# Layer 0's full tiles of a three-layer cross network: products made ahead in their load buffer, their low parts formed by adding DMAs

## The chip, the cores and the metric

The kernel runs on one NeuronCore of a Trainium2 chip. The metric is device time in microseconds (us), the median of several runs. The engines are TensorE (PE, its weight loads PEld), VectorE (DVE), ScalarE (ACT), GpSimd (POOL) and SyncE (SP, which here only issues DMAs). They run side by side, each through its own list of instructions in order, and wait for each other by semaphores. PE writes its sums to PSUM; everything else lies in SBUF.

## What is computed

Input `x` has 512 batch rows, 39 fields and 16 columns `d`. A three-layer network works on each column alone:

```python
def _cin(x, Ws, bs):
    F0 = x.shape[1]
    h = x
    outs = []
    n = len(Ws)
    for i, (W, b) in enumerate(zip(Ws, bs)):
        L = W.shape[-1]
        Fk = h.shape[1]
        Wr = W.reshape(F0, Fk, L)
        z = jnp.einsum('bfd,bgd->bfgd', x, h)
        cur = jax.nn.relu(jnp.einsum('bfgd,fgl->bld', z, Wr) + b[None, :, None])
        if i != n - 1:
            h = cur[:, :L // 2]
            direct = cur[:, L // 2:]
        else:
            direct = cur
        outs.append(direct)
    return jnp.concatenate(outs, axis=1).sum(-1)
```

All widths `L` are 128. Layer 0 pairs 39 fields with 39; layers 1 and 2 pair the 39 fields with the 64 kept rows of the layer before. Everything is float32.

## The kernel before

**Tiles.** One chunk is one of the 16 columns `d`: 512 batch rows on the free axis. The pairs lie on the 128 partitions: a tile is 128 pairs by 512. Layer 0 has 7 tiles (symmetric pairs folded, the last one special), layers 1 and 2 have 20 each. Two tiles make a group; a layer's last odd tile is a group of its own. For a group VectorE multiplies the loaded `x` rows (`xb` for layers 1 and 2, `xr` for layer 0, both in SBUF) with the layer's other factor, which lies in PSUM (`h_in1`, `h_in2`; for layer 0 `x3p`, a copy of `x3`). TensorE then multiplies each tile with its 128x128 weights and adds into `acc[layer]`.

**Two ways to multiply.** A native tile is one float32 matmul with `wn`, which the trace records as two. A split tile uses the faster fp32r format three times: ScalarE rounds the product `z` to `zh` (L468), somebody forms the low part `zl = z - zh`, and TensorE adds `wh*zh`, `wl*zh` and `wh*zl` (L687). Tile 19 of layers 1 and 2 needs two terms, layer 0's last tile one. The table `MIX` (L47) says for each group who splits: `(v, p, n)` are tiles split by VectorE (L394; its product then lies in PSUM as `zv`), tiles split by GpSimd (L589), and native ones. VV is two by VectorE, PP two by GpSimd, PN one by GpSimd and one native, V1 layer 0's last tile.

**Order.** `STEPS` (L58) is the order in which VectorE, ScalarE, GpSimd and TensorE all walk through the groups of an iteration `i`. The text writes s0 to s23: s0 to s9 are layer 1 of chunk `i` (groups 0 to 7, 9, 8), s10 to s13 the last four groups of layer 2 of chunk `i-1`, s14 to s17 layer 0 of chunk `i+1`, s18 to s23 the first six groups of layer 2 of chunk `i`. Iteration -1 and the layers 1 and 2 of iteration 0 are native throughout, since the split weights aren't ready. Iterations 1 to 12 are a hardware loop, 13 to 16 are written out; 15 has no layer 0, 16 only s10 to s13.

**Who waits for whom.** Products go through a ring of 8 buffers, so a product waits until TensorE has used the group 8 earlier. VectorE makes step s, and then splits step s-1 if that is its own; for that split it waits until ScalarE has rounded s-1. In ScalarE's list stand, between the roundings: the ReLU of layer 1 (L478, two instructions that write `h_in2`, then L482), `LAG[1]` = 7 steps after s9 and so ahead of the rounding of s16; the copy of `x3` (L496) behind the rounding of s17; the ReLU of layer 2 (L489) ahead of s20; the ReLU of layer 0 (`h_in1`) ahead of s22. `h_in2` may be written only when VectorE has made s13, its last reader, and VectorE's s18 waits for it; s0 waits for `h_in1`. GpSimd adds two running sums (L596, L603) in each iteration. SyncE issues all DMAs in order, each behind the step that frees its buffer.

## Time and profile before

| | us |
|---|---|
| three runs | 567.93, 567.96, 568.71 (median 567.96) |
| the profiled execution's own time | 569.13 |
| span of its trace, first to last instruction | 567.3 |
| PE busy | 559.6 (99%) |
| VectorE busy | 534.4 (94%) |
| GpSimd busy | 515.7 (91%) |
| ScalarE busy | 389.5 (69%) |
| DMA: share of the 16 engines' span | 57.6% |

Busy shares are means over the whole span with its start and its end. Matmuls overlap and their ends are modelled, so TensorE can read as busy in a stretch in which it waits a few tenths; the distance from one matmul's start to the next is the safer number. In a timeline a record's duration overlaps the next one's by some 0.1 us, so an instruction's cost in a full queue is the distance of starts, which the text calls its pitch. The granted TensorE clock is 1.0, its higher level of 2.4 GHz, throughout.

### The profile page before, as it was taken

How to read it: one execution, taken by the hardware profiler on the slowest of the kernel's cores; microseconds unless marked ns; L12 is line 12 of the kernel's file. 1: busy time of each engine (PE TensorE's matmuls, PEld its weight loads, DVE VectorE, ACT ScalarE, POOL GpSimd, SP SyncE). 2: the span in 40 equal slices, each digit the busy share in tenths (PEclk: the TensorE clock that was granted, in tenths of full speed). 3: DMA queues.
4: the chain of work that ended last, by engine and by line, in shares of the span. 5: the costliest groups of instructions: out<-in, count | busy, mean ns of one | idle time of the engine just before them, and what ended most of it. 6: DMA issues, size and time to landing. Idle time of an engine off the chain costs nothing.

```text
span 567.3 us, 7654 instructions
## 1 busy us (share of the span) xinstructions
PE 559.6 (99%) x2013; PEld 374.8 (66%) x2013; DVE 534.4 (94%) x484; ACT 389.5 (69%) x517; POOL 515.7 (91%) x336
## 2 busy tenths in 40 slices
PE   8999999999999999999999999999999999999997
PEld 3445676767666676776766667676676766666665
DVE  4679999999999999999999999999999999999984
ACT  2354786967769676776967768586776967667562
POOL 2287999999999999999999999999999999999984
PEclk9999999999999999999999999999999999999999
DMA  8995991937739185581937639194672918540001
GB/s 316 425 412 219 422 420 60 348 143 248 270 99 355 64 316 202 195 317 70 325 128 281 236 134 341 50 339 172 226 290 81 362 76 285 215 149 0 1 2 37
DMA packets 21103, 122.41 MB, mean 216 GB/s; under 512 B 2400, under 2 KB 3552, under 8 KB 8928
## 3 DMA queue, kind: packets, MB, share of 16 engines
q1 hardware_dynamic: 21088, 122.24, 57.6%
q8 instruction: 6, 0.10, 0.1%
q14 instruction: 9, 0.07, 0.0%
HBM read 121.70 MB, written 0.52 MB: 215 GB/s over the span
## 4 chain that ended last, share of the span: by engine, by line
PE 85%; DMA 5%; POOL 3%; issue 3%; ACT 2%; DVE 1%; SPq 0%; POOLq 0%; ACTq 0%; DVEq 0%
PE acc L689 85%; DMA xr<-in_xr_rows 5%; POOL zl L589 2%; POOL wl L576 1%; DVE z L381 1%; ACT zh L468 1%; ACT h_in L478 0%; POOL sum L603 0%; DVE zv L381 0%; ACT direct L482 0%; DVE sum L440 0%; ACT x3p L496 0%; POOL wh L570 0%; PE acc L727 0%; SPq L312 0%
## 5 line engine op out<-in xcount | busy, mean ns | idle before, releaser
L589 POOL TENSOR_TENSOR zl<-z,zh 128x512 fp32r<-128x512 f32 (+1 forms) x273 | 461.4, 1726 | 21.7 <-ACT zh L468 21.5
L381 DVE TENSOR_TENSOR z<-xb,h_in 128x1024 f32<-128x1024 f32 x259 | 306.2, 1215 | 11.8 <-issue 5.5
L468 ACT ACTIVATE zh<-z 128x512 fp32r<-128x512 f32 (+1 forms) x273 | 216.5, 798 | 109.3 <-DVE z L381 93.6
L689 PE MATMUL acc<-zh,wh 128*128 128x512 f32 x546 | 283.2, 523 | 1.5 <-POOL zl L589 1.2
L689 PE MATMUL acc<-zl,wh 128*128 128x512 f32 x531 | 209.2, 394 | 0.0
L689 PE MATMUL acc<-zh,wl 128*128 128x512 f32 x500 | 196.9, 394 | 0.0
L689 PE MATMUL acc<-z,wn 128*128 128x512 f32 x334 | 170.3, 591 | 0.0
L689 PEld LDWEIGHTS acc<-zh,wh 128*128 128x128 f32 x546 | 102.6, 188 | 69.9 <-issue 39.8
L689 PEld LDWEIGHTS acc<-zh,wl 128*128 128x128 f32 x500 | 94.1, 188 | 53.7 <-issue 40.6
L689 PEld LDWEIGHTS acc<-zl,wh 128*128 128x128 f32 x531 | 99.6, 188 | 22.9
L468 ACT ACTIVATE zh<-zv 128x1024 fp32r<-128x1024 f32 (+1 forms) x91 | 87.2, 958 | 38.6 <-DVE zv L381 36.4
L394 DVE TENSOR_TENSOR zl<-zv,zh 128x1024 fp32r<-128x1024 f32 x76 | 93.1, 1225 | 0.5
L381 DVE TENSOR_TENSOR zv<-xb,h_in 128x1024 f32<-128x1024 f32 x61 | 74.7, 1224 | 0.0
L689 PEld LDWEIGHTS acc<-z,wn 128*128 128x128 f32 x334 | 62.7, 188 | 13.9
L381 DVE TENSOR_TENSOR z<-xr,x3p 128x1024 f32<-128x1024 f32 (+1 forms) x34 | 40.7, 1199 | 3.8 <-DMA xr<-in_xr_rows 3.7
L478 ACT ACTIVATE h_in<-acc,bias 64x512 f32<-64x512 f32 x62 | 40.2, 649 | 1.7 <-PE acc L689 0.5
L689 PE MATMUL acc<-z,xb 128*128 128x512 f32 (+2 forms) x78 | 35.1, 601 | 1.5 <-DVE xb L416 1.2
L576 POOL TENSOR_TENSOR wl<-xb,wh 128x128 fp32r<-128x128 f32 (+1 forms) x23 | 12.5, 578 | 22.0 <-ACT wh L456 21.8
L381 DVE TENSOR_TENSOR zv<-xr,x3p 128x1024 f32<-128x1024 f32 (+1 forms) x30 | 28.7, 957 | 0.1
L689 PEld LDWEIGHTS acc<-z,xb 128*128 128x128 f32 (+2 forms) x78 | 14.2, 189 | 21.7 <-issue 19.7
L482 ACT ACTIVATE direct<-acc,bias 64x512 f32<-64x512 f32 x30 | 20.6, 687 | 0.8
L603 POOL TENSOR_TENSOR sum<-sum,direct 128x512 f32<-128x512 f32 x15 | 19.5, 1299 | 0.0
(36 smaller groups left out, 84.9 us busy)
## 6 DMA issues: line engine op xcount, KB each, us to landing
xb<-in_x_rows SPq DMA_DIRECT2D x80, 1024.0 KB, 6.3
xr<-in_xr_rows SPq DMA_DIRECT2D x15, 1024.0 KB, 5.4
xr<-in_xr_rows SPq DMA_DIRECT2D x16, 768.0 KB, 4.6
x<-in_x_rows SPq DMA_DIRECT2D x16, 256.0 KB, 3.2
xb<-in_w SPq DMA_DIRECT2D x2, 768.0 KB, 12.3
xr<-in_xr_rows SPq DMA_DIRECT2D x2, 512.0 KB, 5.4
xb<-in_w SPq DMA_DIRECT2D x2, 512.0 KB, 10.5
xb<-in_w0a SPq DMA_DIRECT2D x1, 448.0 KB, 5.3
```

Source lines behind the costliest of these rows:

```text
L381: dve.tensor_tensor(to, xs[0:rw, t0:t0 + n, :], h[layer][0:rw, :].unsqueeze(1).to_broadcast([rw, n, B]), ALU.mult).then_inc(z_made, 1)
L394: dve.tensor_tensor(zl[0:rw, slot, :, :], zv[0:rw, :, :], zh[0:rw, zh_at(slot):zh_at(slot) + 2, :].bitcast(F32), ALU.subtract).then_inc(ve ...
L468: act.activation(zh[0:rw, zh_at(slot):zh_at(slot) + k, :], src, ACT.Copy).then_inc(zh_ready, 1)
L478: act.activation(h[layer + 1][half * H:(half + 1) * H, :], acc[layer][0:H, :], ACT.Relu, bias=bias[0:H, layer:layer + 1]).then_inc(h_ready ...
L482: act.activation(direct, acc[layer][H:L, :], ACT.Relu, bias=bias[H:L, layer:layer + 1]).then_inc(acc_read[layer], 1)
L576: pool.tensor_tensor(wl[:, at:at + many, :], stage[:, s0:s0 + many, :], wh[:, at:at + many, :].bitcast(F32), ALU.subtract).then_inc(w_spli ...
L589: pool.tensor_tensor(zl[0:rw, slot, 0:p, :], z[0:rw, slot, 0:p, :], hi.bitcast(F32), ALU.subtract).then_inc(pool_split, 1)
L603: pool.tensor_tensor(sum01[:], sum01[:], direct01[:], ALU.add).then_inc(added01, 1)
L689: mm = pe.matmul(into[:], w, zz, start=first and k == order[0] and m == 0, stop=last and k == order[-1] and m == len(terms) - 1)
```

## The change

- **Layer 0's three full groups leave the ring and the order of steps** (from iteration 1 on; s14, s15 and s16 no longer occur). VectorE multiplies group k in place in its load buffer `xr` (`make_early`), group 0 after s19 of the iteration before, group 1 after s1, group 2 after s10. ScalarE rounds the product twice, directly behind its rounding of the same step (`round_early`): to `zh_early`, and with scale -1 to `zl_early`. GpSimd issues a DMA after s21, s2 and s11 that adds the product to `zl_early` (`add_early`), which leaves the low part. TensorE uses the groups after s4, after s12 and before s17. All six tiles are split ones, with weights of their own.
- **The mix of layers 1 and 2.** Layer 1's group 7 (s7) goes from PN to VN: one tile split by VectorE, one native, so its product is made by two instructions. Group 8 (s9 in layer 1, s13 in layer 2) goes from PN to PP in both. An iteration so has 8 native tiles in place of 11, and none in layer 0.
- **Ring of seven**, 21 steps an iteration, and `LAG[1]` of 9: the ReLU of layer 1 now stands ahead of s18's rounding.
- **Start.** Layer 0 of iteration 0 is native too; the first two loads of `xb[1]`, which holds the staged weights, wait for TensorE's s17 of iteration 0 in place of that of iteration -1. SyncE loads `xr` by group and waits for the adding DMAs before it loads over their source.

```diff
-RING = 8
-
-LAG = {0: 5, 1: 7, 2: 7}
+RING = 7
+
+LAG = {0: 5, 1: 9, 2: 7}
 Q = P // 4
 
 
 
-VV, PP, PN, V1 = (2, 0, 0), (0, 2, 0), (0, 1, 1), (1, 0, 0)
-PS = PP
-MIX = {0: [VV, PN, PP, V1],
-       1: [VV, PN, PP, PN, VV, PN, PP, PN, PN, PS],
-       2: [PP, PN, VV, PN, PP, PN, VV, PN, PN, PS]}
+VV, PP, PN, VN, V1 = (2, 0, 0), (0, 2, 0), (0, 1, 1), (1, 0, 1), (1, 0, 0)
+PS, EARLY = PP, None
+MIX = {0: [EARLY, EARLY, EARLY, V1],
+       1: [VV, PN, PP, PN, VV, PN, PP, VN, PP, PS],
+       2: [PP, PN, VV, PN, PP, PN, VV, PN, PP, PS]}
...
+EARLY_GROUPS = 3
+EARLY_TILES = EARLY_GROUPS * GROUP
+IN_RING = [s for s, (layer, g, _) in enumerate(STEPS) if MIX[layer][g] is not EARLY]
+assert len(IN_RING) % RING == 0
...
+MADE_AFTER = {19: 0, 1: 1, 10: 2}
+ADDED_AFTER = {21: 0, 2: 1, 11: 2}
+USED_AT = {4: 0, 12: 1, 17: 2}
...
+def early_of(i, k, made):
+
+    return EARLY_GROUPS * (i if made and k == 0 else i - 1) + k
...
+def early_buffer(par, k, made):
+
+    return par if (k == 1 or (made and k == 0)) else 1 - par
...
+def early_count(i, par, k):
+
+
+    return (early_of(i, k, False) - early_buffer(par, k, False)) // 2 + 1
+
+
+def early_due(i, k, made):
+
+    if not isinstance(i, int):
+        return True
+    return 0 <= i <= D - 3 if made and k == 0 else 1 <= i <= D - 2
...
     if not isinstance(i, int):
-        return list(range(len(STEPS)))
-    return [s for s, (_, _, off) in enumerate(STEPS) if 0 <= i + off < D]
+        return IN_RING
+    return [s for s, (_, _, off) in enumerate(STEPS) if 0 <= i + off < D and (i < 1 or s in IN_RING)]
...
 def from_stage(i, s):
 
-    return isinstance(i, int) and (i < 0 or (i == 0 and STEPS[s][0] > 0))
+    return isinstance(i, int) and i < 1
...
-        zh = sb("zh", [P, RING // 2 * 3, B], F32R)
+        zh = sb("zh", [P, RING * GROUP, B], F32R)
+        zh_early = sb("zh_early", [P, 2, GROUP, B], F32R)
+        zl_early = sb("zl_early", [P, 2, GROUP, B], F32R)
+        wh_early = sb("wh_early", [P, EARLY_TILES, L], F32R)
+        wl_early = sb("wl_early", [P, EARLY_TILES, L], F32R)
...
+            def load_shifted(chunk, g):
+                t0, t1 = GROUP * g, GROUP * g + tiles_of(0, g)
+                sp.dma_start(xr[:, t0:t1, :], xr_rows[chunk, :, t0:t1, :]).then_inc(xr_in[g], 16)
+
+            def early_landed(i, k, par):
+                sp.wait_ge(early_in[early_buffer(par, k, False)], 16 * early_count(i, par, k))
...
+                if first:
+                    for g in range(4):
+                        sp.wait_ge(z_made, groups_over(0, STEP[0, g]))
+                        load_shifted(2, g)
                 for q in range(x_loads):
+                    if q == 3 and not (first or last):
+                        early_landed(i, 0, par)
+                        load_shifted(i + 2, 0)
...
+                    if first and q < 3:
                         sp.wait_ge(w_split[0], W_PARTS[0])
-                        sp.wait_ge(group_used, groups_over(-1, C_LAST))
-                    elif first and q < 3:
                         sp.wait_ge(w_split[1], W_PARTS[1])
-                        sp.wait_ge(group_used, groups_over(0, A_LAST))
+                        sp.wait_ge(group_used, groups_over(0, C_LAST if q < 2 else A_LAST))
...
-                if not last:
-                    for q in range(2):
-                        sp.wait_ge(z_made, groups_over(i, STEP[0, XLOAD * q + 1]))
-                        load_shifted(i + 2, q)
+                if not (first or last):
+                    early_landed(i, 1, par)
+                    load_shifted(i + 2, 1)
+                    sp.wait_ge(z_made, groups_over(i, C_LAST))
+                    load_shifted(i + 2, 3)
+                    early_landed(i, 2, par)
+                    load_shifted(i + 2, 2)
...
                         dve.wait_ge(h_ready[layer], 2 * (i + 1))
+                t0 = GROUP * g
+                xs = xr if layer == 0 else xb[(par + off) % 2]
                 if v:
                     if not (isinstance(i, int) and vect_over(i, s) == 1):
                         dve.wait_ge(vect_split, vect_over(i, s) - 1)
-                    to = zv[0:rw, 0:n, :]
-                else:
+                    made = dve.tensor_tensor(zv[0:rw, 0:v, :], xs[0:rw, t0:t0 + v, :],
+                                             h[layer][0:rw, :].unsqueeze(1).to_broadcast([rw, v, B]), ALU.mult)
+                if v < n:
                     if not (isinstance(i, int) and over <= RING):
                         dve.wait_ge(group_used, over - RING)
-                    to = z[0:rw, slot, 0:n, :]
-                t0 = GROUP * g
-                xs = xr if layer == 0 else xb[(par + off) % 2]
-                dve.tensor_tensor(to, xs[0:rw, t0:t0 + n, :], h[layer][0:rw, :].unsqueeze(1).to_broadcast([rw, n, B]),
-                                  ALU.mult).then_inc(z_made, 1)
+                    made = dve.tensor_tensor(z[0:rw, slot, v:n, :], xs[0:rw, t0 + v:t0 + n, :],
+                                             h[layer][0:rw, :].unsqueeze(1).to_broadcast([rw, n - v, B]), ALU.mult)
+                made.then_inc(z_made, 1)
...
+            def make_early(i, k):
+
+                d = i + 2 if k == 0 else i + 1
+                pair = xr[:, GROUP * k:GROUP * (k + 1), :]
+                dve.wait_ge(xr_in[k], 16 * (d + 1))
+                if k == 0:
+                    dve.wait_ge(x3_ready, d + 1)
+                dve.tensor_tensor(pair, pair, h[0][:].unsqueeze(1).to_broadcast([P, GROUP, B]),
+                                  ALU.mult).then_inc(early_made, 1)
...
             def split(i, s):
 
                 rw, slot = P, slot_of(i, s)
+                v = mix(i, s)[0]
...
                     make(i, s, par)
                     if waiting is not None:
                         split(i, waiting)
+                    if s in MADE_AFTER and early_due(i, MADE_AFTER[s], True):
+                        make_early(i, MADE_AFTER[s])
                     waiting = s if mix(i, s)[0] else None
...
+            def round_early(i, k, par):
+
+                n, at = early_of(i, k, True), early_buffer(par, k, True)
+                pair = xr[:, GROUP * k:GROUP * (k + 1), :]
+                if not (isinstance(n, int) and n < 2):
+                    act.wait_ge(early_used, n - 1)
+                act.wait_ge(early_made, n + 1)
+                act.activation(zh_early[:, at, :, :], pair, ACT.Copy).then_inc(early_rounded, 1)
+                act.activation(zl_early[:, at, :, :], pair, ACT.Copy, scale=-1.0).then_inc(early_rounded, 1)
...
                     if s == C_LAST + LAG[0] and not (number and i > D - 2):
                         relu_out(0, i, groups_over(i, A_LAST), groups_over(i, C_LAST), direct01[0:H, :])
                     round_products(i, s)
+                    if s in MADE_AFTER and early_due(i, MADE_AFTER[s], True):
+                        round_early(i, MADE_AFTER[s], par)
...
-            round_weights(0, range(4))
-            for layer, t in NATIVE:
-                if layer == 0:
-                    act.activation(wn[:, NATIVE[0, t], :], stage[:, stage_at(0, t), :], ACT.Copy).then_inc(w0_native, 1)
+            whole = stage[:, stage_at(0, 0):stage_at(0, EARLY_TILES), :]
+            act.activation(wh_early[:], whole, ACT.Copy).then_inc(w_rounded, 1)
+            round_weights(0, (3,))
...
+            def split_early_weights():
+
+                pool.wait_ge(w_rounded, W0_ROUNDED)
+                at, t = SPLIT[0, EARLY_TILES], stage_at(0, EARLY_TILES)
+                pool.tensor_tensor(wl_early[:], stage[:, stage_at(0, 0):t, :], wh_early[:].bitcast(F32),
+                                   ALU.subtract).then_inc(w_split[0], 1)
+                pool.wait_ge(w_split[0], 1)
+                pool.tensor_tensor(wh[2 * Q:3 * Q, at, :], stage[2 * Q:3 * Q, t, :], wh[2 * Q:3 * Q, at, :].bitcast(F32),
+                                   ALU.subtract).then_inc(w_split[0], 1)
+                pool.wait_ge(w_split[0], 2)
...
+            def add_early(i, k, par):
+
+                at = early_buffer(par, k, True)
+                pool.dma_start(zl_early[:, at, :, :].bitcast(F32), xr[:, GROUP * k:GROUP * (k + 1), :],
+                               accum_op=ALU.add).then_inc(early_in[at], 16)
...
+            def iteration(i, par):
                 number = isinstance(i, int)
                 for s in steps_of(i):
+                    due = s in ADDED_AFTER and early_due(i, ADDED_AFTER[s], True)
+                    if due:
+                        pool.wait_ge(early_rounded, 2 * early_of(i, ADDED_AFTER[s], True) + 2)
                     split_products(i, s)
+                    if due:
+                        add_early(i, ADDED_AFTER[s], par)
                     if s == 1 and not (number and i < 1):
                         add_first(i - 1)
...
+            def early_group(i, k, par):
+
+                at = early_buffer(par, k, False)
+                if k == 0:
+                    pe.wait_ge(acc_read[0], i + 1)
+                pe.wait_ge(early_rounded, 2 * early_of(i, k, False) + 2)
+                pe.wait_ge(early_in[at], 16 * early_count(i, par, k))
+                for m in range(GROUP):
+                    t, hi = GROUP * k + m, zh_early[:, at, m, :]
+                    pe.matmul(acc[0][:], wh_early[:, t, :], hi, start=t == 0, stop=False)
+                    pe.matmul(acc[0][:], wl_early[:, t, :], hi, start=False, stop=False)
+                    mm = pe.matmul(acc[0][:], wh_early[:, t, :], zl_early[:, at, m, :], start=False, stop=False)
+                mm.then_inc(early_used, 1)
+
+            def iteration(i, par):
                 for s in steps_of(i):
+                    if s == C_LAST and early_due(i, USED_AT[s], False):
+                        early_group(i, USED_AT[s], par)
                     group(i, s)
+                    if s in USED_AT and s != C_LAST and early_due(i, USED_AT[s], False):
+                        early_group(i, USED_AT[s], par)
...
-    nc = bacc.Bacc("TRN2", target_bir_lowering=False, num_devices=1)
+    nc = bacc.Bacc("TRN2", target_bir_lowering=False, num_devices=1, dynamic_dma_scratch_size=2048)
```

In ScalarE's list of a loop iteration before, the two instructions that write `h_in2` stand two roundings ahead of the one of s18; the rows are the roundings of s14 and s15, the ReLU, the roundings of s16 and s17, the copy of `x3`, the rounding of s18:

```order
L468 ACTIVATE zh<-zv 128x1024 [waits z_made]
...
L468 ACTIVATE zh<-z 128x512 [waits z_made]
...
L478 ACTIVATE h_in2<-acc1,bias 64x512 [waits z_made,added01]
L478 ACTIVATE h_in2<-acc1,bias 64x512
L482 ACTIVATE direct01<-acc1,bias 64x512
...
L468 ACTIVATE zh<-z 128x1024 [waits z_made]
...
L468 ACTIVATE zh<-zv 128x512 [waits z_made]
L493 ISA
L496 ACTIVATE x3p<-x3 128x512 [waits z_made,x3_in]
...
L468 ACTIVATE zh<-z 128x1024 [waits z_made]
```

Changed, the ReLU comes behind the rounding of s17 and the copy of `x3`, directly ahead of s18's rounding.

The same stretch of ScalarE's list now, from the rounding of s13 to that of s20; the early pair is layer 0's group 0 of the next iteration:

```order
L525 ACTIVATE zh<-z 128x1024 [waits z_made]
L523 REGISTER_ALU [waits group_used]
L525 ACTIVATE zh<-zv 128x512 [waits z_made]
L560 ISA
L563 ACTIVATE x3p<-x3 128x512 [waits z_made,x3_in]
L541 REGISTER_ALU [waits group_used]
L545 ACTIVATE h_in2<-acc1,bias 64x512 [waits z_made,added01]
...
L534 ACTIVATE zh_early<-xr 128x1024 [waits early_made]
L535 ACTIVATE zl_early<-xr 128x1024
L556 ACTIVATE direct2<-acc2,bias 128x512 [waits added2,group_used]
L523 REGISTER_ALU [waits group_used]
L525 ACTIVATE zh<-zv 128x1024 [waits z_made]
```

Between the roundings of s19 and s20 two early roundings and the ReLU of layer 2 now stand.

In VectorE's list before, three makes of layer 0 and a split stand between s13 and s17; the rows are s15, the split of s14, s16, s17 and s18:

```order
L381 TENSOR_TENSOR z<-xr,x3p 128x1024 [waits group_used]
L394 TENSOR_TENSOR zl<-zv,zh 128x1024 [waits zh_ready]
L377 REGISTER_ALU [waits xr_in1]
L381 TENSOR_TENSOR z<-xr,x3p 128x1024 [waits group_used]
L373 REGISTER_ALU [waits xr_in1]
L381 TENSOR_TENSOR zv<-xr,x3p 128x512 [waits vect_split]
L377 REGISTER_ALU [waits h2_ready,x_in1_0]
L381 TENSOR_TENSOR z<-xb1,h_in2 128x1024 [waits group_used]
```

And now, from s13 over s17 to s18, the split of s17, s19 and the early make:

```order
L424 TENSOR_TENSOR z<-xb0,h_in2 128x1024 [waits group_used]
L418 REGISTER_ALU [waits xr_in3]
L419 TENSOR_TENSOR zv<-xr,x3p 128x512 [waits vect_split]
L423 REGISTER_ALU [waits h2_ready,x_in1_0]
L424 TENSOR_TENSOR z<-xb1,h_in2 128x1024 [waits group_used]
L443 REGISTER_ALU
L446 TENSOR_TENSOR zh<-zv,zh 32x512 [waits zh_ready]
L423 REGISTER_ALU [waits x_in1_0]
L424 TENSOR_TENSOR z<-xb1,h_in2 128x1024 [waits group_used]
L432 ISA
L435 TENSOR_TENSOR xr<-xr,x3p 128x1024 [waits x3_ready,xr_in0]
```

Between s13, the last reader of `h_in2`, and s18, which waits for the new one, only the half-wide s17 is left.

## Rows read from the trace of the kernel before

**Rows 1.** Busy time in one steady stretch; columns by engine, then clock, DMA share, GB/s
```profile
310.00:345.00 35.00, 35.00 (x132) 24.46 (x131) 34.52 (x32) 26.04 (x34) 34.12 (x21) 1.00 0.60 222
```

**Rows 2.** Waits from 100 to 480 us: total us, times, longest
```profile
PEld acc L689 <- POOL zl L589: 10.4, 35, 0.4
DVE zh L391 <- ACT zh L468: 5.0, 12, 0.4
```

**Rows 3.** Timeline of VectorE, steady: start us, duration; idle before it in brackets
```profile
305.04 1.22 DVE L394 TENSOR_TENSOR zl<-zv,zh 128x1024 fp32r<-128x1024 f32 x1
306.18 1.21 DVE L381 TENSOR_TENSOR z<-xr,x3p 128x1024 f32<-128x1024 f32 x1
307.30 0.69 DVE L381 TENSOR_TENSOR zv<-xr,x3p 128x512 f32<-128x512 f32 x1
307.90 1.22 DVE L381 TENSOR_TENSOR z<-xb,h_in 128x1024 f32<-128x1024 f32 x1
309.54 0.68 DVE L391 TENSOR_TENSOR zh<-zv,zh 32x512 fp32r<-32x512 f32 x1 [0.42 <-ACT zh L468]
310.25 1.22 DVE L381 TENSOR_TENSOR z<-xb,h_in 128x1024 f32<-128x1024 f32 x1
...
312.52 1.21 DVE L381 TENSOR_TENSOR z<-xb,h_in 128x1024 f32<-128x1024 f32 x1
313.71 1.23 DVE L394 TENSOR_TENSOR zl<-zv,zh 128x1024 fp32r<-128x1024 f32 x1
```

**Rows 4.** The small split of s17, one an iteration: whole trace, then 60 to 110 us
```profile
L391 DVE TENSOR_TENSOR zh<-zv,zh x15: 682/683/686, 40.3 to 512.9; 32x512 fp32r<-32x512 f32 x15
L391 DVE TENSOR_TENSOR zh<-zv,zh x2: 682/682/683, 72.9 to 106.7; 32x512 fp32r<-32x512 f32 x2
```

**Rows 5.** Timeline of TensorE, steady: a PN group, then a PP group, then the next
```profile
302.34 1.02 PE L689 MATMUL acc<-z,wn 128*128 128x512 f32 x2
...
303.90 0.40 PE L689 MATMUL acc<-zh,wh 128*128 128x512 f32 x1
...
305.27 1.02 PE L689 MATMUL acc<-z,wn 128*128 128x512 f32 x2
```

**Rows 6.** GpSimd's low parts by shape: busy us, mean ns; idle before
```profile
L589 POOL TENSOR_TENSOR zl<-z,zh 128x1024 fp32r<-128x1024 f32 x106 | 254.1, 2404 | 18.2 <-ACT zh L468 18.0
L589 POOL TENSOR_TENSOR zl<-z,zh 128x512 fp32r<-128x512 f32 x167 | 212.8, 1295 | 3.5 <-ACT zh L468 3.5
```

**Rows 7.** Timeline of iteration 0, s17 to s18, VectorE and ScalarE
```profile
35.50 0.69 DVE L381 TENSOR_TENSOR zv<-xr,x3p 128x512 f32<-128x512 f32 x1
35.67 1.06 ACT L468 ACTIVATE zh<-z 128x1024 fp32r<-128x1024 f32 x1 [1.75 <-DVE z L381]
36.64 0.58 ACT L468 ACTIVATE zh<-zv 128x512 fp32r<-128x512 f32 x1
37.12 0.60 ACT L496 ACTIVATE x3p<-x 128x512 f32<-128x512 f32 x1
37.64 1.32 ACT L478 ACTIVATE h_in<-acc,bias 64x512 f32<-64x512 f32 x2
39.04 1.22 DVE L381 TENSOR_TENSOR z<-xb,h_in 128x1024 f32<-128x1024 f32 x1 [2.86 <-issue]
```

**Rows 8.** Timeline of ScalarE, steady: the ReLU of layer 2, the rounding of s20
```profile
312.04 0.68 ACT L489 ACTIVATE direct<-acc,bias 128x512 f32<-128x512 f32 x1
312.65 1.03 ACT L468 ACTIVATE zh<-zv 128x1024 fp32r<-128x1024 f32 x1
```

**Rows 9.** SyncE's issues of the `xr` loads: ns min/median/max; then us to landing
```profile
L267 SPq DMA_DIRECT2D xr<-in_xr_rows x31: 328/333/518, 3.1 to 477.3; - x31
...
DMA to landing us min/median/max: 4.2/5.3/20.0
```

**Rows 10.** VectorE's s0 of iteration 1
```profile
46.67 1.23 DVE L381 TENSOR_TENSOR zv<-xb,h_in 128x1024 f32<-128x1024 f32 x1
```

120 lines of the change are left out of this document (52 added, 68 removed).

## The prediction, made before the changed kernel ran

> **What bounds the kernel now.** The page's busy shares put TensorE first, so I went on to a steady stretch, and there four engines are nearly equal: in 35 us VectorE is busy for 34.52 and GpSimd for 34.12, beside a TensorE that reads as always busy [rows 1]. What decides is who waits. From 100 to 480 us VectorE waits for nothing but ScalarE's rounding ahead of the small split of s17, 12 times for 0.42 us, while TensorE's weight loads wait 35 times for GpSimd's low parts [rows 2]. VectorE so sets the pace; the others follow it within some microseconds. Its small split comes once an iteration, at 72.9 us in iteration 1 and at 512.9 in iteration 14 [rows 4]: 440.0 / 13 = 33.85 us a period, of which 33.43 are work and 0.42 the wait.
>
> TensorE's own need checks this. A native tile and a split one take 303.90 - 302.34 = 1.56 us, the next six terms 1.37 [rows 5]: 0.228 a term, 0.69 a split tile, 0.87 a native one. Counted from `MIX`, an iteration has 104 terms and 11 native tiles: 23.7 + 9.6 = 33.3 us. So TensorE is second by half a microsecond, and a change that speeds it up alone gains that half at the most.
>
> **VectorE's work.** Its pitches, start to start [rows 3]: a full make 1.13 (two in 2.27 from 310.25 to 312.52), a half make 0.60, a make followed by a split 1.19, a full split 1.14, the small split 0.71. The change takes away layer 0's full split, 1.19 + 1.14 - 1.13 = 1.20 us. It adds the VN group: two half makes for a full one, 1.20 - 1.13 = 0.07, and a half split, 0.06 + 0.60 = 0.66. The three early makes are of the old size, with one operand in SBUF and one in PSUM as before; I give them the old price (in place, a shape no row shows, between the 1.13 of a make and the 1.14 of a split). Sum: 33.43 - 1.20 + 0.73 = 32.96 us.
>
> **TensorE's work.** 113 terms and 8 native tiles: 25.8 + 7.0 = 32.8 us, 0.5 less. **GpSimd's.** Full subtractions go from 7 to 8, half ones from 11 to 7, two sums stay: 8 x 2.40 + 9 x 1.30 = 30.9 us [rows 6], and three DMA issues at x each. No row shows an issue by GpSimd. Bounds: the 0.33 of one of SyncE's [rows 9], and 2.40, GpSimd's longest instruction. With x = 1 it is 33.9 us. The Trainium skill (DMA: Bandwidth & Descriptors, "SWDGE vs HWDGE vs iDMA" and "Latency and other measured facts") says that GpSimd's own cores compute the descriptors of a DMA which it issues, with about 1 us to the first byte; by that, as an estimate, three issues are 3 us and GpSimd again stays under the period below. **ScalarE's.** Six early roundings come in, layer 0's three roundings go, two half ones grow to full: 12 full and 12 half ones become 18 and 9, 6 x 1.06 - 3 x 0.58 = +4.6 us [rows 7] on an engine that has 9 us free in 35 [rows 1]. So by sums alone all would fit in 33 us. The price lies in the order.
>
> **The first wait, for `h_in2`.** VectorE's s18 needs `h_in2`, which may not be written before VectorE's s13 is done. Before, s14 to s17 and a split lay between. Now only s17 does, 0.60 us, and ScalarE has in front of the ReLU the rounding of a step just made, the rounding of s17 and the copy of `x3`. This very order of ScalarE's list stands once in the old trace, in iteration 0, whose ReLU is late too [rows 7]: s17 starts at 35.50, the roundings follow at 35.67 and 36.64, the copy at 37.12, the ReLU at 37.64, and s18 starts at 39.04. That is 3.54 us after s17 in place of 0.60: **a wait of 2.94 us in each iteration**. Nothing covers it, since VectorE has no slack and its list is in order. Lower bound: the ReLU directly behind s13, with 1.4 us to s18 [rows 7], leaves 0.9. Upper bound: if ScalarE comes late to s13's rounding or TensorE late to s9, a rounding more, 4.0. I take 2.94, the row with the same list. The old 0.42 ahead of the small split goes, since the rounding of s17 now comes ahead of the ReLU.
>
> **The second wait, at the split of s20.** After s19 VectorE makes group 0 early at e, then s20 and s21, and wants to split s20 at e + 1.13 + 1.13 + 1.19 = e + 3.45. ScalarE needs the early product, done 1.22 after e and seen 0.03 later; then come two early roundings of 0.97 each (36.64 - 35.67) [rows 7], the ReLU of layer 2 (312.65 - 312.04 = 0.61) and the rounding of s20 to the start of its split (313.71 - 312.65 = 1.06) [rows 3, 8]. That is e + 4.86. **A wait of 1.41 us**, between 1.2 and, if ScalarE is behind when e ends, 2.5. The same sum for the other two early groups: behind s1 the wait at the split of s4 is 0.1 (after the early pair ScalarE has two roundings to catch up with), behind s10 none, as s10 is rounded ahead of the pair.
>
> **The rest, hidden.** A product made early and its adding DMA have long ways: group 0 is added about 14 us after s17 and used after s4 of the next iteration, 10 us on; group 1 has as much. The short one is group 2: added behind GpSimd's s11, about when VectorE is at s17, and needed ahead of TensorE's s17, which may be about 11 us later before the ReLU of layer 0 makes VectorE's s0 late. A load of that size lands in 4.2 to 20.0 us, 5.3 in the middle [rows 9]; an adding one isn't shown, so I take 5.3 and hold it hidden. SyncE waits for these landings with its `xb` loads behind; they have an iteration's time. The ring of seven costs nothing while VectorE is the pace and TensorE follows three to four groups behind. TensorE's new idle time, 37.4 - 32.8 = 4.6 us, is in pieces; the clock stays at 2.4 GHz in every row shown.
>
> **The sum.** Period 32.96 + 2.94 + 1.41 + 0.1 = 37.41, against 33.85: +3.56, times 13 (from s17 of iteration 1 to that of 14) = **+46.3 us**. Before that, s0 to s17 of iteration 1 took 72.9 - 2.24 - 46.67 = 24.0 us [rows 3, 4, 10]; now it is 15 makes, three full splits and the VN group, 22.5: -1.5. After it, iteration 14 has the first wait and no early group 0: from s17 to the split of s20 it takes 3.54 + 1.19 + 0.71 + 2.26 + 1.19 = 8.9 for 6.4, +2.5. Start: layer 0 of iteration 0 is native, 7 x 0.87 for 4.5 us, and the first load of `xb[1]` waits for it; seven makes of VectorE (7.9 us) cover its 5.3 us and the ReLU. Between 0 and +2; I take +0.5. Iterations 15 and 16: +0.7 for VectorE, -0.5 for TensorE, taken as nothing. Sum +47.8. The profiled execution took 569.13 in all, so 616.9 for such a one; it lay 1.2 above the median of 567.96, so **616 us**, slower by 8.5%.
>
> **Rivals.**
> 1. *Only the first wait.* If ScalarE got through the early pair sooner, the period is 36.0: 13 x 2.15 - 1.5 + 2.5 + 0.5 gives 597 (590 to 604). Against it: the pair's length is the row's.
> 2. *Only the second.* If s18 found `h_in2` ready, 34.5: about 575 (570 to 590). Against it: rows 7 show the wait with this list.
> 3. *GpSimd or the DMAs become the bound.* GpSimd's sum passes 37.4 from x = 2.2; at x = 3 it is 39.9 and the time 13 x 2.5 more, 648. An adding DMA of over 11 us does the same through the ReLU of layer 0: at 12.5, 13 x 1.5 more, 636. So 630 to 660. For it: GpSimd's queue also holds what the issue waits for, and the loads show 20.0 once, in the crowded start.
> 4. *Faster.* If both waits stayed under 33.85 - 32.96 = 0.9 us together, VectorE's 33.0 would set the pace: 13 x -0.85 less 1.5 gives 556. It needs a ScalarE that stands ready at s13 and at the early product with nothing in front; its list says otherwise. This would be the gain that the sums of work promise.
> 5. *No change*: the waits happen to eat just the 0.9. Nothing points there.
>
> **How the numbers follow.** Forecast 604 to 630: 0.70 (its waits between 2.5 + 1.2 and 4.0 + 1.5). Rival 1 0.08, rival 2 0.06, rival 3 0.10, rival 4 0.04, no change 0.02. The range 595 to 640 holds the forecast, most of rival 1 and a part of rival 3, over 8 in 10. A measurement of this kernel can tell about 0.2% from no change; by that, faster 0.04, same 0.02, slower 0.94.
>
> **What the changed profile would show.** In the waits VectorE's make of s18 should wait for the ReLU of layer 1 some 2.9 us, 14 times, and its full split for ScalarE some 1.4 us, 13 times; the small split should no longer wait. Its small splits should stand 37.4 us apart. TensorE's busy time should fall under 95% and its idle time be put down to GpSimd's and VectorE's low parts, not to the early groups' DMA. ScalarE should have some 4.6 us more work an iteration. The prediction is wrong if VectorE hardly waits, if GpSimd is busy without gaps, or if TensorE waits for the adding DMA.

## The result, and the profile after

The changed kernel takes 620.51 us (620.33 to 621.21, 4 runs), the kernel before 568.34 in the same session: a ratio of 1.0917, 95% interval 1.0898 to 1.0936. The profiled execution has a span of 618.7 us, against 567.3 before: 51.4 us more. In the page's list of busy times TensorE stands at 91%; the last line is the adding DMA, with its median time to landing:

```profile
PE 560.2 (91%) x2054; PEld 382.9 (62%) x2054; DVE 526.6 (85%) x498; ACT 439.2 (71%) x552; POOL 514.2 (83%) x331
...
zl_early<-xr POOLq DMA_DIRECT2D x42, 512.0 KB, 6.8
```

The same 35 us as in [rows 1] show no engine that is always busy:

```profile
310.00:345.00 35.00, 31.23 (x122) 22.34 (x121) 30.46 (x30) 26.26 (x32) 30.70 (x18) 1.00 0.71 217
```

In the view of the waits, from 100 to 520 us, the line on the small split of [rows 2] is gone. Two lines for VectorE stand there, and one for TensorE that the sum had no term for:

```profile
POOL zl L664 <- ACT zh L525: 50.5, 33, 2.5
...
DVE z L424 <- ACT h_in L545: 33.4, 11, 3.0
...
PE acc L772 <- ACT direct L556: 18.5, 11, 1.7
DVE zl L449 <- ACT zh L525: 15.8, 11, 1.4
```

VectorE's timeline answers to [rows 3], with s17 at 332.93, s18 at 336.66, the early product at 339.77 and the split of s20 at 344.68:

```profile
332.93 0.69 DVE L419 TENSOR_TENSOR zv<-xr,x3p 128x512 f32<-128x512 f32 x1
336.66 1.22 DVE L424 TENSOR_TENSOR z<-xb,h_in 128x1024 f32<-128x1024 f32 x1 [3.04 <-ACT h_in L545]
337.91 0.68 DVE L446 TENSOR_TENSOR zh<-zv,zh 32x512 fp32r<-32x512 f32 x1
338.63 1.22 DVE L424 TENSOR_TENSOR z<-xb,h_in 128x1024 f32<-128x1024 f32 x1
339.77 1.21 DVE L435 TENSOR_TENSOR xr<-xr,x3p 128x1024 f32<-128x1024 f32 x1
...
344.68 1.22 DVE L449 TENSOR_TENSOR zl<-zv,zh 128x1024 fp32r<-128x1024 f32 x1 [1.44 <-ACT zh L525]
```

ScalarE's timeline beside it has the rounding of s17, the copy and the ReLU in the order of [rows 7], then the early pair (L534, L535) and the ReLU of layer 2 ahead of the rounding of s20:

```profile
334.01 0.58 ACT L525 ACTIVATE zh<-zv 128x512 fp32r<-128x512 f32 x1
334.62 0.60 ACT L563 ACTIVATE x3p<-x 128x512 f32<-128x512 f32 x1
335.16 1.31 ACT L545 ACTIVATE h_in<-acc,bias 64x512 f32<-64x512 f32 x2
...
341.01 1.06 ACT L534 ACTIVATE zh_early<-xr 128x1024 fp32r<-128x1024 f32 x1 [0.50 <-DVE xr L435]
341.98 1.04 ACT L535 ACTIVATE zl_early<-xr 128x1024 fp32r<-128x1024 f32 x1
343.05 0.69 ACT L556 ACTIVATE direct<-acc,bias 128x512 f32<-128x512 f32 x1
343.63 1.02 ACT L525 ACTIVATE zh<-zv 128x1024 fp32r<-128x1024 f32 x1
```

The small splits, which [rows 4] show 33.85 us apart, are now (562.2 - 75.9) / 13 = 37.41 us apart in the mean:

```profile
L446 DVE TENSOR_TENSOR zh<-zv,zh x14: 683/683/685, 75.9 to 562.2; 32x512 fp32r<-32x512 f32 x14
```

The granted clock is 1.00 throughout this stretch, but not at the start. In iteration 1 TensorE waits 2.31 us for a low part, and behind that hole the clock falls to its 1.2 GHz level for some 3.5 us (the windows with columns as in [rows 1]):

```profile
57.66 0.57 PE L772 MATMUL acc<-zh,wh 128*128 128x512 f32 x1 [2.31 <-POOL zl L664]
...
58.00:60.00 2.00, 2.00 (x6) 1.58 (x5) 2.00 (x2) 0.49 (x1) 2.00 (x3) 0.50 0.98 402
60.00:62.00 2.00, 2.00 (x5) 1.06 (x5) 2.00 (x4) 1.66 (x2) 1.65 (x2) 0.66 1.06 421
```

VectorE has no wait from there to s17 at 70.91, so this fall doesn't lengthen the start.

### The profile page after: what moved, and what is told of

Its sections match the earlier page's. It is cut to its first block, busy times and chain, and to the rows that moved or that the text cites. A ratio compares the mean times of both kernels' runs of the same rounds, so it can differ in the third digit from the quotient of the medians.

```text
span 618.7 us, 7901 instructions
## 1 busy us (share of the span) xinstructions
PE 560.2 (91%) x2054; PEld 382.9 (62%) x2054; DVE 526.6 (85%) x498; ACT 439.2 (71%) x552; POOL 514.2 (83%) x331
## 4 chain that ended last, share of the span: by engine, by line
PE 35%; issue 22%; DVE 20%; ACT 12%; POOL 6%; DMA 4%; DVEq 1%; POOLq 0%; ACTq 0%; SPq 0%
PE acc L772 30%; DVE z L424 9%; POOL zl L664 6%; ACT zh L525 6%; DVE xr L435 5%; DVE zv L419 4%; ACT h_in L545 2%; DMA xb<-in_x_rows 2%; ACT zl_early L535 2%; PE acc L801 2%; DMA zl_early<-xr 2%; DVE zh L446 1%; ACT x3p L563 1%; PE acc L785 1%; PE acc L786 1%
## 5 line engine op out<-in xcount | busy, mean ns | idle before, releaser
L664 POOL TENSOR_TENSOR zl<-z,zh 128x1024 fp32r<-128x1024 f32 (+1 forms) x228 | 433.7, 2036 | 67.7 <-ACT zh L525 67.6
L424 DVE TENSOR_TENSOR z<-xb,h_in 128x1024 f32<-128x1024 f32 (+1 forms) x259 | 300.8, 1185 | 54.5 <-ACT h_in L545 36.5
L525 ACT ACTIVATE zh<-z 128x1024 fp32r<-128x1024 f32 (+1 forms) x228 | 193.1, 858 | 91.5 <-DVE z L424 86.3
L772 PE MATMUL acc<-z,wn 128*128 128x512 f32 x242 | 124.0, 593 | 0.0
L772 PEld LDWEIGHTS acc<-zh,wl 128*128 128x128 f32 x456 | 86.0, 189 | 39.2 <-issue 26.2
L449 DVE TENSOR_TENSOR zl<-zv,zh 128x1024 fp32r<-128x1024 f32 (+1 forms) x76 | 85.0, 1118 | 19.8 <-ACT zh L525 19.6
L525 ACT ACTIVATE zh<-zv 128x512 fp32r<-128x512 f32 (+1 forms) x90 | 79.7, 886 | 16.5 <-DVE zv L419 13.3
L419 DVE TENSOR_TENSOR zv<-xb,h_in 128x1024 f32<-128x1024 f32 (+1 forms) x76 | 85.0, 1118 | 3.2 <-DMA xb<-in_x_rows 3.2
L534 ACT ACTIVATE zh_early<-xr 128x1024 fp32r<-128x1024 f32 x42 | 44.7, 1063 | 31.7 <-DVE xr L435 30.2
L435 DVE TENSOR_TENSOR xr<-xr,x3p 128x1024 f32<-128x1024 f32 x42 | 51.0, 1214 | 0.0
L535 ACT ACTIVATE zl_early<-xr 128x1024 fp32r<-128x1024 f32 x42 | 43.8, 1042 | 0.0
```

What stands on the lines that cost most here:

```text
L419: made = dve.tensor_tensor(zv[0:rw, 0:v, :], xs[0:rw, t0:t0 + v, :], h[layer][0:rw, :].unsqueeze(1).to_broadcast([rw, v, B]), ALU.mult)
L424: made = dve.tensor_tensor(z[0:rw, slot, v:n, :], xs[0:rw, t0 + v:t0 + n, :], h[layer][0:rw, :].unsqueeze(1).to_broadcast([rw, n - v, B]), ...
L435: dve.tensor_tensor(pair, pair, h[0][:].unsqueeze(1).to_broadcast([P, GROUP, B]), ALU.mult).then_inc(early_made, 1)
L449: dve.tensor_tensor(zl[0:rw, slot, 0:v, :], zv[0:rw, 0:v, :], zh[0:rw, zh_at(slot):zh_at(slot) + v, :].bitcast(F32), ALU.subtract).then_in ...
L525: act.activation(zh[0:rw, zh_at(slot):zh_at(slot) + k, :], src, ACT.Copy).then_inc(zh_ready, 1)
L534: act.activation(zh_early[:, at, :, :], pair, ACT.Copy).then_inc(early_rounded, 1)
```

## The experiments

The theory was: VectorE sets the pace, and two waits, made by where ScalarE's ReLU and the early pair stand in its list, take more than the saved work. Rivals: GpSimd and the added DMAs; TensorE; or one cause that shows as two waits. "Period" is the mean distance of VectorE's small splits.

**1. The lag alone, in the kernel before.**

```diff
-LAG = {0: 5, 1: 7, 2: 7}
+LAG = {0: 5, 1: 9, 2: 7}
```

> The kernel before, with one number changed: the lag of layer 1's ReLU from 7 to 9, so that ScalarE writes h_in2 ahead of step 18's rounding, behind the rounding of step 17 and the copy of x3, instead of ahead of step 16. Nothing else of the change is in it. Theory (the wait for h_in2 is made by where that ReLU stands on ScalarE): VectorE's step 18 waits 2.9 to 3.1 us in each of iterations 1 to 14, the wait of 0.4 us at the small split behind it goes, the period rises from 33.85 to about 36.4, and the kernel takes about 603 us (598 to 608). Rival (the loss comes from VectorE's three steps being gone between 13 and 17, or from the added DMAs, and the lag is harmless): the time stays within 570.

Measured: 607.09 us, ratio 1.0685 (1.0668 to 1.0703), a period of 36.6. Its VectorE has, with s17 at 326.01,

```profile
329.73 1.22 DVE L381 TENSOR_TENSOR z<-xb,h_in 128x1024 f32<-128x1024 f32 x1 [3.03 <-ACT h_in L478]
```

One number costs 38.7 us in the kernel before, where the whole change costs 52.2, with no early tile and no added DMA, and with s14 to s16 still between s13 and s18. The wait is as expected; the period grew by 2.8 and not 2.6, of which 0.1 is a new wait at the split of s20; the rest isn't placed.

**2. The ReLU one step earlier, in the changed kernel.** `LAG[1]` 8 for 9: ahead of s17's rounding.

> The changed kernel with the lag of layer 1's ReLU at 8: it stands ahead of step 17's rounding instead of behind it and the copy. Theory: ScalarE writes h_in2 some 1.2 us earlier (r17 0.58 and the copy 0.60 are then behind it), but it can still not begin before VectorE has made step 13, and only step 17 stands between 13 and 18, so that the wait does not go: 3.04 falls to about 1.8, the small split then waits about 0.1, the period is 36.2, and the kernel takes about 604 us (600 to 610). Rival (ScalarE's place of the ReLU is all there is to the wait): the wait goes to under 0.5 and the time to about 585. Rival (PE or GpSimd bounds the changed kernel): 618 to 621.

Measured: 605.79 us, ratio 1.0663 (1.0646 to 1.0681), period 36.29. The wait is 2.03 us at its longest and doesn't go; the expected 1.8 was a little low. So 1.0 of the 3.04 came from the rounding of s17 and the copy. The other 2.0 aren't the distance of s13 to s18 alone, since the rounding of s13 still stands ahead of the ReLU. With s17 at 361.07 and s18 at 363.79, ScalarE has

```profile
360.05 2.19 ACT L525 ACTIVATE zh<-z 128x1024 fp32r<-128x1024 f32 x2 [0.86 <-DVE z L424]
362.27 1.33 ACT L545 ACTIVATE h_in<-acc,bias 64x512 f32<-64x512 f32 x2
```

A ReLU ahead of that rounding would leave 0.9 us by the prediction's own lower bound, an estimate from [rows 7]. That place was never run, so how the 2.0 divide between the rounding and the distance isn't shown. The second wait stays, 1.3 us.

**3. The adding DMAs taken out.** The low part is left without its product, as the expectation says.

```diff
-                pool.dma_start(zl_early[:, at, :, :].bitcast(F32), xr[:, GROUP * k:GROUP * (k + 1), :],
-                               accum_op=ALU.add).then_inc(early_in[at], 16)
+                pool.memset(zl_early[0:1, at, 0, 0:1].bitcast(F32), 0.0).then_inc(early_in[at], 16)
```

> The changed kernel with its adding DMAs taken out: GpSimd writes one element of the low part instead, and raises the same semaphore (this leaves the addition of the product out of the low parts of layer 0's early tiles). Theory (the DMAs and their issue by GpSimd, 0.90 us each, are off the path): within 2 us of the changed kernel, 618 to 622 us, period 37.4. The GpSimd subtractions, 2569 ns for the double tile in the changed kernel, go back towards 2404 if the DMA or its issue lengthens them. Rival (GpSimd is late because of the issues, and passes this on): 3 x 0.90 less per iteration, about 583 us.

Measured: 619.08 us, ratio 1.0896 (1.0878 to 1.0914), period 37.4 with VectorE's two waits unchanged. GpSimd and the DMAs are off the path; that rival is out. But they do something to GpSimd. The rows by shape, 100 to 520 us, of the changed kernel:

```profile
L664 POOL TENSOR_TENSOR zl<-z,zh 128x1024 fp32r<-128x1024 f32 x91 | 225.2, 2596 | 22.7 <-ACT zh L525 22.7
L664 POOL TENSOR_TENSOR zl<-z,zh 128x512 fp32r<-128x512 f32 x78 | 105.7, 1438 | 27.8 <-ACT zh L525 27.8
L670 POOL DMA_DIRECT2D zl_early<-xr x34 | 30.7, 902 | 0.0
```

and without the DMAs:

```profile
L664 POOL TENSOR_TENSOR zl<-z,zh 128x1024 fp32r<-128x1024 f32 x91 | 217.0, 2401 | 41.9 <-ACT zh L525 41.4
L664 POOL TENSOR_TENSOR zl<-z,zh 128x512 fp32r<-128x512 f32 x78 | 99.8, 1292 | 35.7 <-ACT zh L525 35.7
```

The record of an issue is 0.90 us, and with the issues in, the records of the subtractions are 8% and 11% longer; without, they are those of [rows 6]. But these are durations, and GpSimd's pitch tells another story. With the DMAs, an issue and the two full subtractions behind it start at

```profile
332.37 0.99 POOL L670 DMA_DIRECT2D zl_early<-xr  x1
333.07 2.71 POOL L664 TENSOR_TENSOR zl<-z,zh 128x1024 fp32r<-128x1024 f32 x1
335.43 2.71 POOL L664 TENSOR_TENSOR zl<-z,zh 128x1024 fp32r<-128x1024 f32 x1
```

and without, the same two start at 331.55 and 333.92, 2.40 and 2.39 us long. From start to start it is 2.36 us with and 2.37 without: GpSimd does as many subtractions in a full queue as before, and each only ends 0.3 us later behind its start. An issue itself holds the queue for 0.62 to 0.70 us, not for the 0.90 of its record.

**4. The early pair of group 0 behind s22.**

```diff
-MADE_AFTER = {19: 0, 1: 1, 10: 2}
-ADDED_AFTER = {21: 0, 2: 1, 11: 2}
+MADE_AFTER = {22: 0, 1: 1, 10: 2}
+ADDED_AFTER = {23: 0, 2: 1, 11: 2}
```

> The changed kernel with the early pair of group 0 made behind step 22 instead of 19, and its adding DMA behind the low part of step 23 instead of 21. Theory (the second wait is the early pair's two roundings of 1.06 and 1.04 us standing ahead of step 20's rounding): the wait of 1.44 us at the full split of step 20 falls to 0.3 or less, no other takes its place, the period is 36.2 to 36.3, and the kernel takes about 605 us (601 to 610). Rival (ScalarE's extra work is late wherever it stands, and the wait moves to the splits of steps 0 and 4): 617 to 621.

Measured: 628.38 us (626.80 to 630.26), ratio 1.1049 (1.1026 to 1.1072). A miss by 23 us and on the wrong side, of the rival too. The mean granted clock is 0.961, where the changed kernel has 0.996. One stretch of two microseconds a line, from its windows, shows where (columns as in [rows 1]):

```profile
360.00:362.00 2.00, 1.56 (x5) 0.59 (x4) 2.00 (x2) 2.00 (x3) 0.27 (x2) 1.00 0.33 64
362.00:364.00 2.00, 0.00 (x0) 0.00 (x0) 2.00 (x3) 1.80 (x3) 2.00 (x1) 1.00 0.75 199
364.00:366.00 2.00, 1.80 (x4) 1.49 (x5) 2.00 (x3) 0.41 (x1) 2.00 (x4) 0.53 0.49 127
366.00:368.00 2.00, 2.00 (x6) 1.18 (x4) 2.00 (x4) 1.33 (x3) 2.00 (x3) 0.62 1.04 199
```

and TensorE's timeline there:

```profile
361.17 0.40 PE L772 MATMUL acc<-zl,wh 128*128 128x512 f32 x1
364.20 0.79 PE L772 MATMUL acc<-zh,wh 128*128 128x512 f32 x1 [2.63 <-POOL zl L664]
364.79 0.63 PE L772 MATMUL acc<-zh,wl 128*128 128x512 f32 x1
365.21 0.63 PE L772 MATMUL acc<-zl,wh 128*128 128x512 f32 x1
```

TensorE waits 2.63 us for one low part, GpSimd's of step 2, which waits for a rounding behind ScalarE's next early pair. Behind that hole the granted clock is 0.53, the 1.2 GHz level, and the terms come 0.43 us apart in place of 0.23. In the changed kernel a steady iteration has three holes, 1.68 us at TensorE's first matmul of layer 2 (the wait for `direct`), 1.07 at the low part of step 22 and 1.04 at this one, and the windows there read 1.00. With the first of them gone TensorE is earlier, and its idle time falls together into one hole.

**5. The same, with the hole filled.** Were it the idleness, more work would make it faster.

```diff
                     elif k == 0:
+                        if s == 2 and early_due(i, 0, False):
+                            pe.wait_ge(acc_read[0], i + 1)
+                            for _ in range(10):
+                                pe.matmul(acc[0][:], wh_early[:, 0, :], wh_early[:, 0:4, :].rearrange("p t l -> p (t l)"),
+                                          start=True, stop=True)
                         pe.wait_ge(pool_split, pool_over(i, s))
```

> The version with the early pair of group 0 behind step 22, and ten more matmuls on constant weights, into the accumulator of layer 0 while nothing is in it, ahead of TensorE's wait for the low part of step 2 in iterations 1 to 14: about 2.3 us of work in the hole of 2.6 us that this version has there. They add nothing to the result. Theory (the granted clock of 0.5 behind that hole comes from TensorE's idleness in it, and the slow matmuls make h_in2 late in the next steps): the clock stays at 1.0, the period falls from 38.1 to 36.9 (its one period with little of the drop), and the kernel takes about 614 us (611 to 617), faster with more work on TensorE. Rival (the clock falls for another reason, such as the total of TensorE's work, or the drop costs nothing as TensorE waits again later): 627 us or more.

Measured: 610.82 us, ratio 1.0754 (1.0736 to 1.0772), clock 0.999: the theory's way, a little more of it than its 611 to 617. 140 matmuls more, which compute nothing that is used, take 17.6 us away. The hole has become

```profile
349.81 2.23 PE L756 MATMUL acc<-wh_early 128*128 128x512 f32 x9
352.42 0.50 PE L777 MATMUL acc<-zh,wh 128*128 128x512 f32 x1 [0.38 <-POOL zl L664]
352.75 0.39 PE L777 MATMUL acc<-zh,wl 128*128 128x512 f32 x1
352.98 0.40 PE L777 MATMUL acc<-zl,wh 128*128 128x512 f32 x1
```

and the period is 36.5 from the second on (36.6 in the mean of all thirteen). VectorE's waits are now nearly what experiment 4 had expected of them: 3.0 for `h_in2`, and at two of its full splits 0.3 us each at most, 5.3 in all over eleven iterations:

```profile
DVE z L424 <- ACT h_in L545: 33.4, 11, 3.0
...
DVE zl L449 <- ACT zh L525: 5.3, 22, 0.3
```

So the second wait is the pair's place, and it was the clock that hid this in experiment 4: in that kernel ScalarE's `direct` waited 13.4 us in 11 times for TensorE, and the rounding of s20 behind it.

**6. The pair behind s20.** `MADE_AFTER = {20: 0, ...}`, nothing else.

> The changed kernel with the early pair of group 0 made, and rounded, behind step 20 instead of 19: ScalarE then has step 20's rounding ahead of the pair's two (1.06 and 1.04 us), and the ReLU of layer 2 ahead of both. Theory (the second wait is the pair standing ahead of step 20's rounding, and where that pair goes must leave the ReLU of layer 0 and TensorE's next pair in time, which step 22 didn't): VectorE's wait of 1.44 us and TensorE's of 1.7 us for acc2 both go, the granted clock stays at 1.0, the period is 36.0 to 36.2, the kernel takes about 602 us (599 to 606). Rival (any other place moves the wait or opens a hole on TensorE, as step 22 did): 615 us or more.

Measured: 614.40 us, ratio 1.0807 (1.0789 to 1.0825): nearly the rival's. The single periods, from the starts of the small splits, are of two kinds, six of 36.4 to 36.7 and seven of 37.2 to 37.3. The windows from split to split give the clock of each (columns as in [rows 1]); four of the thirteen:

```profile
148.82:185.32 36.50, 33.96 (x127) 24.54 (x126) 32.83 (x31) 28.33 (x35) 32.88 (x21) 0.95 0.78 241
185.32:222.50 37.18, 34.72 (x131) 25.01 (x130) 32.92 (x32) 28.32 (x36) 32.80 (x21) 0.95 0.77 240
334.27:371.46 37.19, 34.13 (x134) 24.70 (x133) 32.91 (x31) 28.32 (x35) 32.84 (x21) 1.00 0.79 239
371.46:407.96 36.50, 33.38 (x130) 24.05 (x130) 32.83 (x31) 28.32 (x35) 32.84 (x21) 1.00 0.76 244
```

A long period isn't the one in which the clock fell, but the one behind it: all seven follow a period at 0.95, and of the other six only the last does. The hole of TensorE is there with and without the fall, 2.54 us at 161.52 us with the terms 0.43 apart behind it, 2.47 at 347.66 with a clock of 1.00. It isn't experiment 4's hole: it stands at step 22, whose low part GpSimd makes behind step 21's, an issue and a running sum, and step 21's waits for a rounding that stands behind the pair. VectorE's wait at the split of s20 is gone as expected, but 0.5 to 1.0 us now stand at the split of s0, 8.6 in 11 times from 100 to 520 us.

**7. Both moves together.** `LAG[1]` 8 and the pair behind s20.

> The changed kernel with both moves: the lag of layer 1's ReLU 8 instead of 9, and the early pair of group 0 behind step 20 instead of 19. Theory (the two waits are separate and add up): 36.29 us per iteration with the lag alone, less 1.3, 35.0 us; about 588 us (585 to 592). Rival (the waits overlap, so that with one gone the other grows): 598 us or more.

Measured: 614.64 us, ratio 1.0802 (1.0780 to 1.0824), clock 0.968. The time is the rival's: the two don't add up. The ReLU for `h_in2` stands earlier in ScalarE's list but now waits up to 0.8 us for TensorE's end of layer 1, in most iterations, and VectorE waits up to 2.8 us for it. TensorE's hole of 2.5 us is at step 22 here too.

**8. The next early pair moved too,** group 1's from behind s1 to behind s4.

> The version with the ReLU's lag at 8 and the early pair of group 0 behind step 20, and now the pair of group 1 made and rounded behind step 4 instead of 1, its adding DMA behind the low part of step 5 instead of 2. Theory (behind the two waits of VectorE lies a third chain: the pair of group 1, 2.0 us on ScalarE ahead of step 2's rounding, makes GpSimd's low part and TensorE's step 2 late, in one hole of over 2.5 us behind which the clock is halved; TensorE then ends layer 1 late, and h_in2 waits for it): the hole splits up, the clock stays at 1.0, the wait for h_in2 is back at 2.0, the period is 34.9 to 35.2, and the kernel takes about 589 us (585 to 594). Rival (TensorE is bound elsewhere in the iteration): over 602 us.

Measured: 613.97 us, ratio 1.0806 (1.0788 to 1.0824), clock 0.974. The theory fell, and its premise with it: it placed the hole of experiment 7 at step 2, where experiment 4 has it, but it was at step 22, behind the other pair, and there it stays.

```profile
341.73 1.30 POOL L664 TENSOR_TENSOR zl<-z,zh 128x512 fp32r<-128x512 f32 x1 [2.74 <-ACT zh L525]
...
347.52 0.50 PE L772 MATMUL acc<-zh,wh 128*128 128x512 f32 x1 [2.46 <-POOL zl L664]
```

TensorE is what bounds this kernel: in the windows from 348 to 382 us it is busy throughout, and its 32.8 us of work, this hole of 2.5 and the 1.7 that four microseconds at a clock of 0.57 lose make 37.0 of this period of 37.2. The two periods that have a clock of 1.00 and none below it ahead of them take 35.5 and 35.8, so that even without the fall of the clock the expected 34.9 to 35.2 isn't reached. Group 0's pair takes 2.0 us of ScalarE during which no rounding for GpSimd is made, so GpSimd's low part of step 21 waits 2.74 us, and behind it an issue and a running sum stand ahead of that of step 22. In the steady iterations of experiments 6 to 8 TensorE has no second hole of over 1 us, with group 1's pair behind s1 or behind s4.

**9. The old split of layers 1 and 2 in the changed kernel.**

```diff
-       1: [VV, PN, PP, PN, VV, PN, PP, VN, PP, PS],
-       2: [PP, PN, VV, PN, PP, PN, VV, PN, PP, PS]}
+       1: [VV, PN, PP, PN, VV, PN, PP, PN, PN, PS],
+       2: [PP, PN, VV, PN, PP, PN, VV, PN, PN, PS]}
```

> The changed kernel with the old split of layers 1 and 2: group 8 is half split by GpSimd and half whole again in both layers, and layer 1's group 7 half split by GpSimd (VectorE loses one make and one split of 512 columns in exchange for a whole make, 0.73 us per iteration; GpSimd loses two half subtractions' worth). Theory (in the changed kernel VectorE's work and its waits make the period, and nothing else does): 37.41 less 0.73, 36.7 us, about 610 us (608 to 613). Rival (ScalarE or TensorE paces the waits, so that VectorE's saved work becomes idle time): 618 us or more.

Measured: 609.03 us, ratio 1.0701 (1.0675 to 1.0727). The mean period is the expected 36.7, but that is two parts which cancel. Eleven of the thirteen are 36.4 to 36.5: VectorE's share is as counted, and there is 0.3 more, which the expectation didn't have. With s13 half whole again, its rounding has 512 columns and not 1024, and `h_in2` comes sooner:

```profile
328.43 1.22 DVE L424 TENSOR_TENSOR z<-xb,h_in 128x1024 f32<-128x1024 f32 x1 [2.72 <-ACT h_in L545]
```

The other two are 37.1 and, the last, 39.1. In each of them TensorE waits longer for an adding DMA (2.01 and 3.69 us, ahead of an early group), and the clock is lowered behind that hole. From 100 to 520 us it waits for an adding DMA in each iteration here, 18.3 us in 11 times, so the DMAs, off the path in the changed kernel, aren't off it in every version.

**10. The new split alone, in the kernel before.** The edit is that of 9 the other way, with the two-part make and split of the changed kernel and room for it in `zh`.

> The kernel before with the changed kernel's new split of layers 1 and 2 alone (group 8 wholly split by GpSimd in both, layer 1's group 7 half split by VectorE), zh widened for it. Theory (VectorE, with 33.43 us of work, is the bound, and this gives it a make of 512 columns and a split of 512 more in exchange for one of 1024): the period rises by 0.7 to 34.6, and the kernel takes about 578 us (576 to 580). Rival (GpSimd's two more subtractions, or TensorE, become the bound): 583 us or more.

Measured: 578.88 us, ratio 1.0190 (1.0173 to 1.0207), period 34.5, as expected: 0.65 us for the counted 0.73.

**11. The start: one load behind layer 0.**

```diff
-                        sp.wait_ge(group_used, groups_over(-1, C_LAST))
+                        sp.wait_ge(group_used, groups_over(0, C_LAST))
```

> The kernel before with one wait changed: the first load of the second chunk buffer in iteration 0 waits until TensorE has used the last group of layer 0 of iteration 0, as in the changed kernel, and no longer only that of iteration -1; the other loads queue behind it. Theory (in the changed kernel the start lost 0.25 us in place of the gain of 1.0 because VectorE's steps 0 and 4 of iteration 1 wait for these loads, 2.32 and 0.93 us): this load is issued at about 42 us and not 26.84, step 0 of iteration 1 comes at 47.5 to 48.5 and not 46.67, a wait for a load of 0.5 to 1 us stands ahead of step 4, and the kernel takes 1.5 to 2.5 us longer, about 570.3 us (569.5 to 571). Rival (the loads are early enough here and the start is bound by VectorE's own work): under 569 us.

Measured: 569.64 us, ratio 1.0027 (1.0017 to 1.0037), 1.4 us more. The load is issued at 40.74, and VectorE's s0 of iteration 1, which waits for nothing in [rows 10], reads

```profile
46.41 1.23 DVE L381 TENSOR_TENSOR zv<-xb,h_in 128x1024 f32<-128x1024 f32 x1 [0.72 <-DMA xb<-in_x_rows]
```

The expected wait at s4 isn't there. The profiled execution, at 568.60 us the fastest of nine, shows only a part of the price: counted from the small split of iteration 0 (39.2 us here, 40.3 before), s0 comes 0.8 us later. In the changed kernel the same place is worse:

```profile
47.51 1.23 DVE L419 TENSOR_TENSOR zv<-xb,h_in 128x1024 f32<-128x1024 f32 x1 [2.32 <-DMA xb<-in_x_rows]
...
55.48 1.23 DVE L419 TENSOR_TENSOR zv<-xb,h_in 128x1024 f32<-128x1024 f32 x1 [0.93 <-DMA xb<-in_x_rows]
```

**12. A try for a better version.** Layer 0's small tile stands ahead of layer 2's last two groups, the ReLU right behind these, and two early products fill the time in which ScalarE writes `h_in2`. The lags and the places of the early groups move with it; of the edit only the order is shown.

```diff
-STEPS = ([(1, g, 0) for g in ORDER] + [(2, g, -1) for g in ORDER[TAIL:]]
-         + [(0, g, 1) for g in range(4)] + [(2, g, 0) for g in ORDER[:TAIL]])
+STEPS = ([(1, g, 0) for g in ORDER] + [(2, g, -1) for g in ORDER[TAIL:-2]]
+         + [(0, g, 1) for g in range(4)] + [(2, g, -1) for g in ORDER[-2:]] + [(2, g, 0) for g in ORDER[:TAIL]])
```

> A version made from what the runs showed, with the changed kernel's work and all its early tiles. The step of layer 0's small tile, with the copy of x3 behind it, stands ahead of the last two groups of layer 2, not behind them; layer 1's ReLU stands ahead of the rounding of layer 2's last group; and VectorE makes the early pairs of groups 0 and 1 right behind that group, while ScalarE writes h_in2, instead of behind steps 19 and 1. Their roundings stay (group 0's behind step 20), group 2's pair is made two steps earlier. Theory (VectorE's work of 32.96 us per iteration is what is left when both waits are gone): h_in2 is ready 1.4 us behind the last group's make, under the 2.4 us of the two early makes; the period is 33.2 to 34.0 and the kernel takes 562 to 575 us. Rival (some other wait, or TensorE's 33 us of work with a hole in it, takes their place): 580 us or more.

Measured: 670.22 us, its four runs from 648.50 to 674.44, which lie too far apart for an interval, with a period of 41.0 in the profiled one. A miss by 95 us and more. The mean granted clock is 0.934 in the profiled execution and 0.982 in the fastest, which still takes 648.50. `h_in2` is indeed no longer waited for. In its place ScalarE waits for an early buffer that TensorE still holds, probably because group 2's pair was made two steps sooner while TensorE reads group 0's after step 4; VectorE's splits in turn wait 64.6 us for roundings from 100 to 520 us. No run parts these waits from the clock:

```profile
ACT zh_early L536 <- PE acc L789: 37.7, 11, 3.5
```

No version here beats the kernel before.

## Why the prediction came out right, and where it missed

**The period** was forecast at 37.41 us and is 37.41. By its terms: the work, 37.41 - 3.04 - 1.44 = 32.93 for 32.96; the wait for `h_in2`, 3.04 for 2.94; the wait at the split of s20, 1.44 for 1.41; the 0.1 at the split of s4 isn't seen. Each term is within 0.1 us; that the sum is right to the last digit is luck, since these errors cancel. Experiments 1 and 2 show the first wait to come from where the ReLU stands in ScalarE's list (the distance's own share wasn't run), 5 the second to be the pair's place, 9 and 10 the price of the split of layers 1 and 2 (0.73 counted, 0.65 in the kernel before).

**What was mis-sized is the ends.** From s17 of iteration 1 to that of iteration 14 it is 486.86 us for 440.00, +46.9 (forecast +46.3). Ahead of it the sum had -1.5 for fewer makes and +0.5 for the start; measured is 70.91 - 70.67 = +0.2. The term of the start was too small: its bound was 0 to +2, but the `xb[1]` loads alone make VectorE wait 2.32 + 0.93 us. I had the first load land in 5.3 us, the median of all `xr` loads, though [rows 9] show 20.0 in the crowded start, and counted one load where eight follow each other: in the view of the DMAs from 20 to 62 us they land in 11.5 us in the median. Experiment 11 shows that this dependency alone costs the kernel before 1.4 us. Behind it, +4.3 for +2.5: s17 to the split of s20 took 9.4 and not 8.9, and 15 and 16, taken as nothing, most of the rest: VectorE's own part came 0.6 us longer for the 0.7 counted, but its last wait for TensorE grew by 0.8 (5.10 for 4.32) where the sum had TensorE 0.5 shorter. The sum in the profile is 51.4 for 47.8, the time 620.5 for 616.

**Rival 3** (GpSimd or the DMAs): an issue held GpSimd's queue for 0.62 to 0.70 us where the sum had 1, and an adding DMA landed in 4.5 to 11.1 us, 6.8 in the middle, where I had taken 5.3. TensorE waited for one in three places, 2.0 us in all; the prediction had named such a wait as a sign of being wrong, but none of the three lies between 100 and 520 us, and the period has no part of them. GpSimd is busy for 369.46 of 420 us, 32.9 an iteration where the sum had 33.9; without the DMAs it is 342.41, 30.5, so that the three cost 2.4 us of busy time, the later ends of the subtractions included. Experiment 3 shows this off the path of the changed kernel. The Trainium skill (DMA: Bandwidth & Descriptors, "SWDGE vs HWDGE vs iDMA") says that GpSimd's own core computes the descriptors of a DMA which it issues; the trace agrees, as each issue holds the queue for 0.62 to 0.70 us. The 1 us to the first byte ("Latency and other measured facts") no row here shows by itself.

**Rival 1** (only the first wait, 597) was argued away by the pair's length, rightly. But its arithmetic took for granted that a wait removed is a period shortened. Experiments 4 and 6 to 8 show that it isn't so here: the 32.8 us of TensorE's work lie close enough below 36 that a hole of 2.5 us and the slow terms behind it make TensorE the pace. Experiment 6 comes nearest to this rival, with the first wait of 3.0 whole, the second gone, and 0.5 us new at the split of s0 in a period that the clock leaves alone. Such a period takes 36.4 to 36.5, where the rival had 36.0, and with those behind a fallen clock the kernel takes 614 us, not 597.

**The sentence on the clock** ("the clock stays at 2.4 GHz in every row shown") was true of the rows shown, all of the kernel before, and held for the changed kernel from 62 us to its last matmul. It missed the 3.5 us behind the hole of 2.31 at 57.66 us, and it said nothing of how near the edge the kernel stood.

**The marks for the profile.** 91% of TensorE, 3.0 and 1.4 us of waits, no wait at the small split, small splits 37.4 apart: as forecast. ScalarE's busy time rose by 3.5 us an iteration (281.44 of 380 us, times 33.85, before; 320.98 of 420, times 37.41, now), where the mark said 4.6. TensorE's idle time goes to GpSimd's low parts, as said (not to VectorE's, which were named too), and 1.7 us an iteration to ScalarE's `direct` of layer 2, which wasn't foreseen: the early pair stands ahead of that ReLU too, and TensorE's first matmul of layer 2 needs the accumulator that it reads.

## What to carry to other kernels

Work taken off the engine that sets the pace also shortens the distance between a producer and its consumer; before you count the gain, ask for each buffer with one copy what still stands between its last reader and its next one, and what stands ahead of its writer in the writer's own list: moving that writer behind one more rounding and a copy cost 1.0 us an iteration here, and moving it by two places cost an otherwise unchanged kernel 38.7 us. Where several engines are within a few per cent of each other, a wait removed is worth only what the next engine allows, and it can be worth less than nothing when it lets TensorE's idle time fall into one hole: look at the granted clock of each variant before judging its idea. When a new task sits on a helper engine, list everybody whose input stands behind it in that engine's queue, not only the engine that you watch. When a trace's durations grow, look at the distance of starts before you call the instructions slower.

## What the runs showed of the hardware that was not expected

- Behind single holes of TensorE of 1.86 us (experiment 7, at 532.53) to 3.69 us (experiment 9, at 520.50) the granted clock fell to 1.2 GHz for some 3.5 to 4 us, in some iterations and not in others of the same kernel (experiment 6: 2.54 us with, 2.47 without). It fell so once in the changed kernel itself (2.31 us, at 57.66), and once each in experiments 1 (1.93 us, at 518.07) and 2 (2.03 us, at 57.32). Behind the changed kernel's steady holes of 1.68, 1.07 and 1.04 us it stayed at 2.4 GHz. With ten matmuls in the hole of experiment 4 it stayed at 2.4 GHz, and the kernel was 17.6 us faster.
- With three adding DMAs of 512 KB an iteration issued by GpSimd, the records of its own subtractions of 1024 columns were 2.60 us long in the mean, and 2.40 without, but their starts stood as close: 2.36 and 2.37 us. One issue has a record of 0.90 us and holds the queue for 0.62 to 0.70. ScalarE and VectorE showed no longer records: a full rounding kept its 1.06 us, a make its 1.22.
